# One semaphore a group instead of one a slot: how GpSimd passes on the landing of gathered rows in a recommender kernel

## The chip, the cores and the metric

The kernel runs on one core of a Trainium2 chip. The metric is the device time of one execution, in microseconds; the lower the better. TensorE (PE in the profile), VectorE (DVE), ScalarE (ACT), GpSimd (POOL) and SyncE (SP) each work off an instruction stream of their own and meet only at semaphores: an instruction waits until a semaphore has reached a value, and adds to another when it is done. A transfer adds 16 to its semaphore in all, and has landed when the 16 are there.

## The reference

2048 persons, each with a history of 100 user numbers. For each, the user's and the item's row are looked up, the history rows are weighed by their product with the user's row and summed, and the three rows of 128 go through two layers with batch norm and a gate.

```python
items_emb = item_table[items]
user_emb = user_table[users]
hist_emb = user_table[history_users]
scores = jnp.einsum('bhd,bd->bh', hist_emb, user_emb)
user_his_emb = jnp.einsum('bh,bhd->bd', scores, hist_emb)
x = jnp.concatenate([items_emb, user_his_emb, user_emb], axis=1)
x = _dice(_batchnorm(x @ W1 + b1, g1, be1), a1)
x = _dice(_batchnorm(x @ W2 + b2, g2, be2), a2)
return x @ W3 + b3
```

Indices beyond the table end are clamped, so many history entries mean the table's last row. The kernel counts those and gathers only the others.

## The kernel before, in words

The persons are sorted by how many of their entries are not the last row, and cut into 16 tiles of 128, one person a partition. For each tile VectorE sorts the indices to the front, so that a tile needs as many slots as its neediest person. A slot is one gather: GpSimd fetches, for each of the 128 partitions, one row of 128 floats (line 520, `gather`). All tiles' slots form one stream; here it is 432 gathers long.

The stream goes through a ring of 16 slots, in 4 groups of 4 (`RING`, `GROUPS`, `GROUP`). Each slot of the ring has a semaphore `landed[s]`, which its gather raises by 16. VectorE does not wait on these 16 semaphores. GpSimd waits on them, one after the other, and raises the one semaphore `arrived` by one for each (`relay`, lines 523 to 527); VectorE waits until `arrived` has the count it needs. GpSimd relays a group after it has issued the third gather of the next group. In the instruction stream a wait and the increment behind it are one instruction, so a relay of a group is four.

A group's way: GpSimd waits for the indices (`idx_ready`) and for the ring group to be free (`rows_free`), and issues four gathers. VectorE (`weigh`, lines 810 to 827) multiplies the group's rows by the user's row (line 812), sums (818), masks (822), and casts the indices of a later group (827). ScalarE (`scale_rows`, line 1237) scales the four rows by their scores; its fourth scale raises `rows_free`. TensorE (`add_rows`, line 1487) adds the four to the tile's sum. Each such product stands in the trace as two rows. A group in which two tiles meet is worked twice, once for each.

The last group of the last tile is different. VectorE's `weigh_end` (lines 830 to 841) takes it in three parts, by `END_PARTS = ((0, 2), (2, 1), (3, 1))`: slots 0 and 1, slot 2, slot 3, each with its own wait:

```python
hold(dve, arrived, g * GROUP + (j + n))
```

ScalarE scales each slot as its part is scored. TensorE has eight idle products ahead of that group (`keep_busy(8)`, line 1457), then adds its four rows, and ScalarE copies the sum out (`pooled_T`, line 1266). From there the tail follows: layer 1 of the last tile (line 1474), batch norm, layer 2 in chunks, the last product. In the tail GpSimd gathers nothing.

Of the kernel before, what the change touches and what calls it, by code (L numbers as in the profile page):

```python
# [18 lines left out]
GROUP = 4  # L19
GROUPS = 4  # L20
RING = GROUP * GROUPS
# [17 lines left out]
def recommender_kernel(nc, items, users, history, item_table, user_table, W1, b1, g1, be1, a1,  # L39
# [33 lines left out]
    with ExitStack() as ctx:  # L73
        def sb(name, shape, dt=F32):
            return ctx.enter_context(nc.sbuf_tensor(name, shape, dt))

        def sem(name):
            return ctx.enter_context(nc.semaphore(name))
# [88 lines left out]
        slot_idx = sb("slot_idx", [P, RING], I32)  # L167
# [137 lines left out]
        keys_cut = sem("keys_cut")  # L305
        sorted_out = sem("sorted_out")
        idx_ready = sem("idx_ready")
        landed = [sem(f"landed{j}") for j in range(RING)]
        arrived = sem("arrived")
        stream_over = sem("stream_over")  # L310
        user_set = sem("user_set")
# [75 lines left out]
        def hold(eng, semaphore, value):  # L387
            if not isinstance(value, int):
                eng.wait_ge(semaphore, value)
                eng.sem_inc(passed, 1)  # L390
            elif value > 0:
                eng.wait_ge(semaphore, value)

        def end_of(eng, t):

            return eng.value_load(ends[0:1, t + 1:t + 2], min_val=MIN_SLOTS * (t + 1), max_val=HIST * (t + 1))
# [61 lines left out]
        def _(pool):  # L458
# [59 lines left out]
            def gather(q, j):  # L518
                s = q * GROUP + j
                nc.gpsimd.indirect_dma_start(rows[:, s, :], None, user_table,  # L520
                                             bass.IndirectOffsetOnAxis(slot_idx[:, s:s + 1], 0)).then_inc(landed[s], 16)

            def relay(q, count):

                for j in range(GROUP):
                    pool.wait_ge(landed[q * GROUP + j], count)
                    pool.sem_inc(arrived, 1)  # L527

            for q in range(GROUPS):
                pool.wait_ge(idx_ready, q + 1)  # L530
                for j in range(GROUP):
                    gather(q, j)
                    if q and j == GROUP - 2:
                        relay(q - 1, 16)
            pool.wait_ge(plan_ready, 1)
            rings = (end_of(pool, TILES - 1) >> 4) + 1
            assert RING == 16
            with pool.Fori(1, rings) as r:
                for q in range(GROUPS):
                    hold(pool, idx_ready, GROUPS * r + (q + 1))  # L540
                    hold(pool, rows_free, GROUPS * r + (q - GROUPS + 1))
                    for j in range(GROUP):
                        gather(q, j)
                        if j == GROUP - 2:
                            if q:
                                relay(q - 1, 16 * r + 16)
                            else:
                                relay(GROUPS - 1, 16 * r)
            relay(GROUPS - 1, 16 * rings)
            pool.sem_inc(stream_over, 1)  # L550

            pool.wait_ge(bn_ready[0], 1)
# [1161 lines left out]
```

## Times and profile before

| | us |
|---|---|
| median of 3 runs | 751.94 |
| lowest, highest | 751.31, 752.42 |
| span of the profiled execution | 998.4 |
| GpSimd busy in it | 495.0 |
| TensorE busy in it | 659.4 |
| VectorE busy in it | 523.1 |
| ScalarE busy in it | 341.5 |

The profile gives no time of the profiled execution beside its span, and that span is a third longer than the timed runs. Times within the trace are counted from the span's start. The stream goes from 28.5 us to 812 us of the span, the tail from there to the end. A row of a view in time gives start, duration, engine, line, operation, and in brackets the engine's idle time before it and what ended it. Waits and increments are run by an engine's sequencer (POOLq is GpSimd's) and don't count as busy.

### The profile page before, as it was taken

Reading aid. Unit: us, or ns where it says so; the run is one execution under the profiler, and the core shown is the slowest. Engines: PE = TensorE matmul, PEld = TensorE weight load, DVE = VectorE, ACT = ScalarE, POOL = GpSimd, SP = SyncE. Lnnn points to the kernel's source line nnn. Section 1 sums busy time; section 2 is a strip of 40 time slices with the busy share of each in tenths; the row PEclk is TensorE's granted clock in tenths of the full one; section 3 lists DMA queues with packets and bytes.
Section 4 is the critical chain, followed back from the end, with each engine's and each line's share of the span. In section 5 each row is a group of like instructions: output and inputs, shape, how many; then the busy total and the mean of one; then the engine's idle time right before and its main releaser. Section 6 shows DMA issues by size and latency. Waiting matters only on the chain.

```text
span 998.4 us, 16415 instructions
## 1 busy us (share of the span) xinstructions
PE 659.4 (66%) x3753; PEld 616.1 (62%) x3753; DVE 523.1 (52%) x1353; ACT 341.5 (34%) x884; POOL 495.0 (50%) x561
## 2 busy tenths in 40 slices
PE   4564665648374655646567556755766479999998
PEld 4463565647364555646466555745665479888877
DVE  7633444335253535444445354554434537999758
ACT  3112222223131322223223222322223248777546
POOL 6646454564646363645554636555554534290036
PEclk8775575757667766667766767768676679999999
DMA  7112111111111111111111111111111110000000
GB/s 214 45 30 45 33 36 33 40 42 30 45 27 43 27 45 30 40 34 35 35 38 33 45 30 40 35 35 40 38 37 33 43 22 2 1 1 1 0 1 2
DMA packets 17237, 34.62 MB, mean 35 GB/s; under 512 B 8104, under 2 KB 8400, under 8 KB 17168
## 3 DMA queue, kind: packets, MB, share of 16 engines
q0 software_dynamic: 14208, 29.13, 11.9%
q1 hardware_dynamic: 2960, 4.67, 1.4%
q8 instruction: 32, 0.52, 0.2%
q14 instruction: 37, 0.30, 0.1%
HBM read 33.76 MB, written 0.01 MB: 34 GB/s over the span
## 4 chain that ended last, share of the span: by engine, by line
PE 46%; another core or an unknown queue 25%; issue 14%; ACT 6%; ACTq 4%; DVE 4%; PEld 0%; DVEq 0%; PEldq 0%
PE ps L1487 15%; PE ps L1546 10%; PE ps L1408 6%; PE ps L1424 4%; ACT scaled L1237 3%; ACTq L1237 2%; PE ps L1474 2%; PE ps L1497 1%; PE ps L1468 1%; PE ps L1561 1%; PE ps L1429 1%; PE ps L1644 1%; PE ps L1457 1%; ACT last_scaled L1247 1%
## 5 line engine op out<-in xcount | busy, mean ns | idle before, releaser
L520 POOL DMA_INDIRECT rows<-in_L_rec_user_table_dram,slot_idx x432 | 412.1, 954 | 374.3 <-ACT scaled L1237 236.6
L1487 PE MATMUL ps<-ident,scaled 128*128 128x128 f32 x984 | 211.6, 384 | 219.9 <-ACT scaled L1237 186.4
L1487 PEld LDWEIGHTS ps<-ident,scaled 128*128 128x128 f32 x984 | 188.8, 285 | 235.4 <-issue 234.5
L1237 ACT ACTIVATE scaled<-rows,work 128x128 f32 (+1 forms) x492 | 157.7, 392 | 253.8 <-remote 168.1
L812 DVE TENSOR_TENSOR prod<-rows,ps 128x512 f32<-128x512 f32 x122 | 83.7, 686 | 156.3 <-POOLq L527 78.3
L1408 PEld LDWEIGHTS ps<-wide,h 128*128 128x128 f32 x512 | 102.5, 299 | 36.5 <-issue 36.5
L1408 PE MATMUL ps<-wide,h 128*128 128x104 f32 x512 | 106.2, 385 | 27.1 <-issue 27.0
L689 DVE SCALAR_TENSOR_TENSOR h<-ps,col_no 128x1024 f32<-128x1024 f32 (+1 forms) x34 | 39.2, 1160 | 154.9 <-ACT ranked L1205 112.0
L1546 PE MATMUL ps<-h,w 128*128 128x256 f32 (+1 forms) x576 | 113.3, 356 | 1.0 <-DVE h L1042 1.0
L1546 PEld LDWEIGHTS ps<-h,w 128*128 128x128 f32 x576 | 99.6, 190 | 12.8 <-issue 1.2
L818 DVE TENSOR_REDUCE work<-prod 128x512 f32 (+1 forms) x122 | 83.7, 686 | 38.2 <-issue 20.5
L1224 ACT ACTIVATE h<-ps,par 128x128 f32<-128x128 f32 x128 | 36.4, 373 | 110.2 <-remote 103.9
L1468 PE MATMUL ps<-both_T,w 128*128 128x128 f32 x512 | 69.8, 292 | 4.4 <-issue 4.4
L1468 PEld LDWEIGHTS ps<-both_T,w 128*128 128x128 f32 x512 | 67.1, 210 | 4.5 <-issue 4.5
L1205 ACT ACTIVATE ranked<-ps 128x104 f32<-128x104 f32 x16 | 4.1, 258 | 152.7 <-remote 104.6
L1424 PE MATMUL ps<-wide,work 128*128 128x128 f32 x160 | 32.2, 306 | 28.0 <-issue 27.9
L556 POOL TENSOR_SCALAR h<-h,scale,shift 128x256 f32<-128x256 f32 (+1 forms) x29 | 22.2, 781 | 48.0 <-DVE h L1042 28.8
L822 DVE SCALAR_TENSOR_TENSOR work<-wide,ends_f,work (+1 forms) x122 | 27.3, 224 | 34.3 <-issue 18.0
L1424 PEld LDWEIGHTS ps<-wide,work 128*128 128x128 f32 x160 | 25.4, 212 | 24.0 <-issue 23.8
L1424 PE MATMUL ps<-wide 128*128 128x128 f32 x160 | 35.9, 379 | 4.8 <-DVE wide L697 4.8
L1424 PEld LDWEIGHTS ps<-wide 128*128 128x128 f32 x160 | 33.9, 299 | 4.9 <-issue 4.9
L1497 PE MATMUL ps<-ident,last_scaled 128*128 128x128 f32 x32 | 12.7, 500 | 32.1 <-ACT last_scaled L1247 27.4
(217 smaller groups left out, 805.2 us busy)
## 6 DMA issues: line engine op xcount, KB each, us to landing
rows<-in_L_rec_user_table_dram,slot_idx POOLq DMA_INDIRECT x432
w<-in_L_rec_W_dram SPq DMA_DIRECT2D x1, 2048.0 KB, 18.0
w<-in_L_rec_W_dram SPq DMA_DIRECT2D x1, 1536.0 KB
h<-in_r_history_users_dram SPq DMA_DIRECT2D x2, 400.0 KB, 3.5
wide<-in_L_rec_user_table_dram,own_idx POOLq DMA_INDIRECT x5
wide<-in_L_rec_item_table_dram,own_idx POOLq DMA_INDIRECT x5
last_row<-in_L_rec_user_table_dram SPq DMA_DIRECT2D x1, 64.0 KB
last_item<-in_L_rec_item_table_dram SPq DMA_DIRECT2D x1, 64.0 KB
```

The costliest lines, as they stand in the source:

```text
L520: nc.gpsimd.indirect_dma_start(rows[:, s, :], None, user_table, bass.IndirectOffsetOnAxis(slot_idx[:, s:s + 1], 0)).then_inc(landed[s], 16)
L689: nc.vector.scalar_tensor_tensor(places[:, of, j, :], rank.rearrange("p (m j) -> p m j", j=2)[:, of, j].unsqueeze(2).to_broadcast(shape), ...
L812: nc.vector.tensor_tensor(prod[:, :, :], rows[:, at, :], user_now.unsqueeze(1).to_broadcast([P, GROUP, D]), ALU.mult).then_inc(multiplied, 1)
L818: nc.vector.tensor_reduce(raw[:, pair], prod[:, :, :], AX_X, ALU.add).then_inc(dotted, 1)
L822: nc.vector.scalar_tensor_tensor(score[:, pair], slot_no[:, bass.ds(g * GROUP, GROUP)], bound, raw[:, pair], op, ALU.mult).then_inc(scored, 1)
L1224: nc.scalar.activation(h1[:, m, t * P:(t + 1) * P], l1_ps[:, m, :], ACT.Identity, bias=b1c[:, m:m + 1]).then_inc(l1_kept, 1)
L1237: nc.scalar.activation(scaled[:, j, :], rows[:, bass.ds((g & (GROUPS - 1)) * GROUP + j, 1), :], ACT.Copy, scale=score[:, bass.ds(g * GROUP ...
L1408: mm = nc.tensor.matmul(rows_ps, places[:, m, j, :], people[:, 2 * m + j, :], start=(j == 0 and m == 0), stop=(j == 1 and m == M1 - 1), sk ...
L1424: return nc.tensor.matmul(of, own_places[i][:, s, :], own_rows[i][:, s, :], start=(i == 0 and s == 0), stop=(i == 1 and s == OWN_SLOTS - 1 ...
L1468: nc.tensor.matmul(l1_ps[:, m, :], w1[:, k, m * P:(m + 1) * P], both_T[:, of:of + P], start=(k == 0 and m == blocks.start), stop=False, sk ...
L1487: mm = nc.tensor.matmul(pooled_ps, scaled[:, j, :], ident[:, :], start=False, stop=False, skip_group_check=True)
L1546: mm = nc.tensor.matmul(l2_ps[c % 2][:, o, 0:w], w2[:, k, o * P:(o + 1) * P], h1[:, k, chunk(c)], start=(k == 0), stop=(k == M1 - 1))
```

## The change

The 16 semaphores `landed` become four, one a group. The four gathers of a group all raise the same one, by 64 in all. GpSimd waits once for the 64 (times the number of rounds) and raises `arrived` by four at once. `arrived` has the same value as before whenever a whole group is passed on. The place of the relay among the gathers is the same, and no other engine's instructions change; lines below 523 move up by one.

```diff
-        landed = [sem(f"landed{j}") for j in range(RING)]
+        landed = [sem(f"landed{q}") for q in range(GROUPS)]
...
-                                             bass.IndirectOffsetOnAxis(slot_idx[:, s:s + 1], 0)).then_inc(landed[s], 16)
-
-            def relay(q, count):
-
-                for j in range(GROUP):
-                    pool.wait_ge(landed[q * GROUP + j], count)
-                    pool.sem_inc(arrived, 1)
+                                             bass.IndirectOffsetOnAxis(slot_idx[:, s:s + 1], 0)).then_inc(landed[q], 16)
+
+            def relay(q, rounds):
+
+                pool.wait_ge(landed[q], rounds * (16 * GROUP))
+                pool.sem_inc(arrived, GROUP)
...
-                                relay(q - 1, 16 * r + 16)
+                                relay(q - 1, r + 1)
                             else:
-                                relay(GROUPS - 1, 16 * r)
-            relay(GROUPS - 1, 16 * rings)
+                                relay(GROUPS - 1, r)
+            relay(GROUPS - 1, rings)
```

GpSimd's instructions for the second group of a round, before. The rows leave out instructions that only wait or raise a semaphore; what they waited for stands behind the next instruction shown.

```order
L389 REGISTER_ALU [waits idx_ready]
L520 DMA rows<-in_L_rec_user_table_dram,slot_idx 128x128 [waits rows_free]
L520 DMA rows<-in_L_rec_user_table_dram,slot_idx 128x128 x2
L526 REGISTER_ALU
L520 DMA rows<-in_L_rec_user_table_dram,slot_idx 128x128 [waits landed0,landed1,landed2,landed3]
```

The same place now.

```order
L389 REGISTER_ALU [waits idx_ready]
L520 DMA rows<-in_L_rec_user_table_dram,slot_idx 128x128 [waits rows_free]
L520 DMA rows<-in_L_rec_user_table_dram,slot_idx 128x128 x2
L525 ISA
L520 DMA rows<-in_L_rec_user_table_dram,slot_idx 128x128 [waits landed0]
```

Four waits have become one ahead of the group's fourth gather, and the register instruction that works out the awaited value has become a fused one (ISA), in this group of the four alone.

GpSimd at the end of the stream, before: the end of the loop, the last relay, and the first operation of the tail (`normalise`, line 556).

```order
L520 DMA rows<-in_L_rec_user_table_dram,slot_idx 128x128 [waits landed8,landed9,landed10,landed11]
L538 ISA
L538 COMPARE_AND_BRANCH
L526 ISA
L556 TENSOR_SCALAR h<-h,scale,shift 128x128 [waits landed12,landed13,landed14,landed15,bn_ready1]
```

The same place now.

```order
L520 DMA rows<-in_L_rec_user_table_dram,slot_idx 128x128 [waits landed2]
L537 ISA
L537 COMPARE_AND_BRANCH
L525 ISA
L555 TENSOR_SCALAR h<-h,scale,shift 128x128 [waits landed3,bn_ready1]
```

The last group, slots 12 to 15 of the ring, was passed on by four instructions that stand behind all gathers; now by one.

## Rows read from the trace of the kernel before

**Rows 1.** The page: the span, and the gathers among the grouped lines (busy, mean; idle).
```profile
span 998.4 us, 16415 instructions
...
L520 POOL DMA_INDIRECT rows<-in_L_rec_user_table_dram,slot_idx x432 | 412.1, 954 | 374.3 <-ACT scaled L1237 236.6 <-issue 111.8 <-DVE slot_idx L827 15.1
```

**Rows 2.** View of line 520: ns least/median/most, first and last start in us.
```profile
L520 POOL DMA_INDIRECT rows<-in_L_rec_user_table_dram,slot_idx x432: 942/947/1440, 28.5 to 808.4; - x144
```

**Rows 3.** GpSimd in time, from 786 us: one group's four gathers.
```profile
786.47 0.95 POOL L520 DMA_INDIRECT rows<-in_L_rec_user_table_dram,slot_idx  x1 [4.22 <-ACT scaled L1237]
787.72 0.95 POOL L520 DMA_INDIRECT rows<-in_L_rec_user_table_dram,slot_idx  x1 [0.30 <-issue]
788.97 0.95 POOL L520 DMA_INDIRECT rows<-in_L_rec_user_table_dram,slot_idx  x1 [0.30 <-ACT scaled L1237]
790.22 0.95 POOL L520 DMA_INDIRECT rows<-in_L_rec_user_table_dram,slot_idx  x1 [0.31 <-issue]
```

**Rows 4.** The waits: who waited for whom, us in all, times, longest.
```profile
ACT scaled L1237 <- remote: 168.1, 21, 9.7
```

**Rows 5.** The engines' busy time in the tail, 823 to 998 us.
```profile
core 0: us, PE busy (x) PEld busy (x) DVE busy (x) ACT busy (x) POOL busy (x), PEclk, DMA share, GB/s
823.00:998.00 175.00, 166.94 (x998) 150.24 (x998) 144.03 (x241) 121.55 (x170) 65.69 (x89) 1.00 0.00 1
```

**Rows 6.** View of line 527, all relays; who waited for it (us, times).
```profile
L527 POOLq EVENT_SEMAPHORE  x432: 17/17/708, 31.1 to 812.2; - x144
...
  DVE prod L812: 91.9, 35
```

**Rows 7.** The same from 787 to 788 us: first and last of four.
```profile
L527 POOLq EVENT_SEMAPHORE  x4: 17/17/17, 787.3 to 787.6; - x4
```

**Rows 8.** The same at the end: last but one group; last group; its middle two.
```profile
L527 POOLq EVENT_SEMAPHORE  x4: 17/17/17, 804.0 to 805.9; - x4
...
L527 POOLq EVENT_SEMAPHORE  x4: 17/17/17, 807.1 to 812.2; - x4
...
L527 POOLq EVENT_SEMAPHORE  x2: 17/17/17, 808.6 to 810.2; - x2
```

**Rows 9.** GpSimd in time: the last two gathers.
```profile
807.10 0.95 POOL L520 DMA_INDIRECT rows<-in_L_rec_user_table_dram,slot_idx  x1 [0.31 <-DMA rows<-in_L_rec_user_table_dram,slot_idx]
808.35 0.94 POOL L520 DMA_INDIRECT rows<-in_L_rec_user_table_dram,slot_idx  x1 [0.30 <-issue]
```

**Rows 10.** VectorE in time: a group after a relay; the stream's last two groups.
```profile
787.91 0.69 DVE L812 TENSOR_TENSOR prod<-rows,ps 128x512 f32<-128x512 f32 x1 [2.84 <-POOLq L527]
...
812.24 1.65 DVE L805 BATCH_NORM_STATS2 stats<-h 128x6 f32<-128x128 f32 x8 [9.04 <-ACT h L1224]
...
814.42 0.69 DVE L812 TENSOR_TENSOR prod<-rows,ps 128x512 f32<-128x512 f32 x1 [0.32 <-issue]
...
816.32 0.22 DVE L822 SCALAR_TENSOR_TENSOR work<-wide,ends_f,work  x1 [0.28 <-DVE work L818]
...
817.29 0.42 DVE L835 TENSOR_TENSOR prod<-rows,ps 128x256 f32<-128x256 f32 x1 [0.65 <-issue]
...
818.80 0.29 DVE L835 TENSOR_TENSOR prod<-rows,ps 128x128 f32<-128x128 f32 x1
...
820.04 0.29 DVE L835 TENSOR_TENSOR prod<-rows,ps 128x128 f32<-128x128 f32 x1
```

**Rows 11.** ScalarE in time: four scales of a group; the last slot's scale.
```profile
817.43 1.28 ACT L1237 ACTIVATE scaled<-rows,work 128x128 f32 x4 [3.28 <-PE ps L1487]
...
821.38 0.40 ACT L1237 ACTIVATE scaled<-rows,work 128x128 f32 x1 [0.28 <-DVE work L840]
```

**Rows 12.** TensorE in time at the end: sums of rows, layer 1, idle products.
```profile
810.45 2.05 PE L1487 MATMUL ps<-ident,scaled 128*128 128x128 f32 x8 [6.16 <-issue]
812.29 3.62 PE L1468 MATMUL ps<-both_T,w 128*128 128x128 f32 x16
...
818.69 1.06 PE L1487 MATMUL ps<-ident,scaled 128*128 128x128 f32 x8
819.58 1.95 PE L1457 MATMUL ps<-ident 128*128 128x128 f32 x16
```

More of the change, by code:

```diff
@@ L533, in _ @@
                     if q and j == GROUP - 2:
-                        relay(q - 1, 16)
+                        relay(q - 1, 1)
             pool.wait_ge(plan_ready, 1)
```

## The prediction

> **What bounds the kernel now.** I read the grouped lines first, then the waits, then GpSimd's own rows in time, and last the end of the stream on four engines.
>
> The grouped lines put the row gathers on GpSimd at the head [rows 1]: 432 of them, 412.1 us busy and 374.3 us idle before them, 236.6 us of that until ScalarE frees a ring group. Compared with the times, this needs care: the profiled execution's span is 998.4 us [rows 1] and the median of the runs is 751.94 us. The page gives no other time of the profiled execution, so I work from its span and have to say where 246 us went. The view of the gather line [rows 2] has its first start at 28.5 and its last at 808.4: 431 steps in 779.9 us. Where nothing blocks, a step is 1.25 us (starts 786.47, 787.72, 788.97 and so on [rows 3]), and 431 x 1.25 = 538.8 us. So 241.1 us of the span lie in longer steps, nearly all of them the waits on the ring [rows 1]; ScalarE in turn waits 168.1 us for a release that the view can't name, 21 times, up to 9.7 us [rows 4]. 998.4 - 241.1 = 757.3 us. That is within 1% of what the runs take, so I read the timed runs as ones in which GpSimd gathers at its own pace of 1.25 us almost without a break, and the long ring waits as something of the profiled execution. From 823 us on the tail is bound by TensorE (166.9 of 175.0 us busy [rows 5]), and the change touches nothing in it.
>
> **The change, part by part.**
>
> *The relays within the stream.* 432 instructions of wait and increment become 108. One is 17 ns [rows 6], and four in a row took from 787.3 to 787.6 [rows 7], so a group with all four slots in hand is passed on about 0.29 us (three steps of 0.1 us) earlier. 324 x 0.1 = 32 us would be the gain if they stood on GpSimd's path. They don't. In program order those four stand between the group's third and fourth gather, which started at 788.97 and 790.22, and they ran while the first was still at work; the step over them is 1.25 us like the two before it [rows 3, 7]. The sequencer runs ahead of the engine and does the relays under a gather. So: 0 on the gathers' pace. If that cover were gone, the bound is 108 groups x 0.29 = 31 us gained; below zero there is one register instruction that becomes a fused one in one of four groups, tens of ns under the same cover.
>
> *VectorE's wait for a full group.* In every group but the last tile's last one VectorE waits for all four slots. When slot 3 is the one that lands last, one wait for 64 ends when the fourth of the old waits ended: 0. When all four are there before GpSimd gets to them, VectorE gets them 0.29 us sooner. The trace has 35 waits of VectorE for a relay, 91.9 us [rows 6]. With the stream held to GpSimd's 1.25 us, a group that VectorE gets 0.29 us sooner ends nothing sooner, since the next gather was not waiting for it. I take 0; the bounds are 0 and 35 x 0.29 = 10 us gained.
>
> *The last group of the last tile.* Here lies the cost. The function weigh_end takes that group in three parts (slots 0 and 1, slot 2, slot 3), each waiting for its own count of arrivals. Before, the counts come one by one as slots land: the last relays stand at 807.1, 808.6, 810.2 and 812.2 [rows 8]. Now the count jumps by four when the last slot is in. On VectorE part 1 starts at 817.29, part 2 at 818.80, part 3 at 820.04 [rows 10]: 1.50 us and 1.24 us, with the sequencer's work. In a run where the stream ends at the landings, the old order hides both: part 1 from 808.6 to 810.1, before slot 2 lands at 810.2; part 2 until 811.4, before slot 3 lands at 812.2. (The group before has landed at 805.9 [rows 8], so VectorE is free: it needs 817.29 - 814.42 = 2.87 us from one group's start to the next part's [rows 10].) Only part 3 follows the last landing. After the change all three do: 1.50 + 1.24 = 2.75 us more (820.04 - 817.29), and from there ScalarE's last scale, TensorE's last product and pooled_T follow one after another [rows 10, 11], so the end moves by the same.
>
> Two things trim it. If the slots landed 1.25 us apart, as they are gathered [rows 9], and not up to 2.0 us apart as in rows 8, part 3 would have been held up by part 2 before: 2.75 - 0.25 = 2.5 us. And TensorE has eight idle products (line 1457) to do before this group. With the group before landed at 805.9, its chain of 0.3 us until the first operation [rows 7, 10], 2.1 us of VectorE and 1.3 us of scales [rows 10, 11], it starts them at about 810.2. They take 1.95 us at the higher clock [rows 12], so it is waiting long before slot 3's scale ends at 812.5 + 1.34 + 0.40 = 814.2. At the lower clock they take about 3.6 us, as 16 rows of line 1468 did (3.62 us [rows 12]); then the first three slots' products end at 815.3, TensorE is 1.1 us late already, and the change costs 2.75 - 1.1 = 1.65 us. The products just before the end ran at the higher clock (1.06 and 1.95 us [rows 12]), so I stay near the top: 2.7 us, bounds 1.65 and 2.75.
>
> *Sum.* 0 + 0 + 2.7 = 2.7 us. Against the profiled span: 757.3 us less the 7.5 us by which VectorE's part 3 came late there (820.04, against the last landing at 812.2 plus 0.3 us from a relay at 787.6 to the operation at 787.91 [rows 7, 10]) is 749.8 us, 2.1 us under the median; that rest I can't place, so I add the sum to the median itself: 751.94 + 2.7 = 754.6 us.
>
> *A rule against the change.* Rows 8 show what an own semaphore per slot gives: four separate landings over 5.1 us. The Trainium skill, "DMA: Bandwidth & Descriptors", section "Why a DMA increments its semaphore by 16 and not by 1", says that with two transfers in flight on one semaphore a count short of the full sum doesn't tell which has landed, and asks for one semaphore per slot in flight. By that rule a shared count of 64 is usable and one of 32 is not, so the early parts can't be had back by a smaller wait: the sum is 2.7 us; were a count of 32 to stand for slots 0 and 1, part 1 could go ahead and it would be 1.24 us.
>
> **The rivals.**
>
> *No change.* VectorE comes so late at the last group that all its slots are there anyway. The trace itself shows that: part 1 starts at 817.29, 5.1 us after the last landing [rows 8, 10]. Any lateness of 2.75 us or more makes the loss zero: 751.9 us. Against it: the lateness is that of a VectorE which sat 9.0 us before line 805 behind a late ScalarE [rows 10], in one of the stalls that the timed runs seem to lack. If the lateness were in the timed runs too, they would take some 757 us by the sum above, not 752.
>
> *Faster.* The relays are on the path after all, at the ends of ring waits: GpSimd gets a freed group, starts a gather, passes on the group before, and VectorE waits for just that, as at 787.6 [rows 7, 10]. Each such turn is worth 0.29 us. It decides from ten turns on (10 x 0.29 = 2.9 us against 2.7 us). One per tile, 16, gives 4.6 us: 751.94 + 2.7 - 4.6 = 750.0 us; all 35 gives 744.5 us. For it: 35 such waits in the trace. Against it: they stand behind ring waits, and the times leave room for hardly any.
>
> *Slower still, by TensorE's clock.* Now TensorE sits idle some 2.7 us longer, with single products in between, before the products that follow pooled_T. After 6.16 us without work eight rows of line 1487 took 2.05 us, later ones 1.06 us [rows 12]. If the 16 rows of line 1474 fell to the lower clock as well, they would take some 1.7 us more (3.62 - 1.95 for 16 rows [rows 12]): 756.3 us. The Trainium skill, "TensorE: Matmul & The Clock Gate", section "HAM oscillation — how this bites in real kernels", names idle gaps as what costs the clock; by it this rival's sum would hold, by the ungated rows the 2.7 us.
>
> **How the numbers follow.** What a measurement of this kernel can tell from no change is about 0.2%, 1.5 us. The lost early parts: 0.58, at 753.6 to 754.9 us, likeliest 754.6. No change: 0.24. Faster: 0.10. Slower by the clock: 0.08. So slower by over 0.2% has 0.66, within 0.2% 0.24, faster 0.10. The range goes from 751.0 us, which takes in most of "no change", to 755.8 us, short of the clock's 756.3 us; the forecast's own range is 753.6 to 755.0 us.
>
> **What would show it.** Relay rows fall from 432 to 108; the step of unblocked gathers stays at 1.25 us, also over a relay; the last relay row is one instead of four. If the step fell below 1.25 us across a relay, the first term is wrong. The three parts' own starts stay 1.50 and 1.24 us apart. The profiled execution may hide the loss: if VectorE reaches the last group late there, as now, the span can stay or fall (fewer instructions recorded, shorter turns at the ring) while the timed runs grow. I am wrong if the timed runs stay within 1.5 us or fall. If a kernel with the new relays in the stream and the old ones for the last group alone were as slow as the change, the loss would lie elsewhere.

## The result, and the profile after

The changed kernel takes **755.33 us** (median of 5 runs, 753.78 to 756.41), the kernel before 751.94 us. The ratio is 1.0047 with a 95% interval of 1.0033 to 1.0062: 3.5 us slower, between 2.5 and 4.7. The forecast was 754.6 us, in a range of 751.0 to 755.8.

The profiled execution of the changed kernel has none of the long waits that filled the one of before. The page's span and gathers, which answer to [rows 1]:

```profile
span 753.6 us, 16091 instructions
...
L520 POOL DMA_INDIRECT rows<-in_L_rec_user_table_dram,slot_idx x432 | 411.4, 952 | 133.3 <-issue 117.6
```

The view of the gather line, which answers to [rows 2] (ns least/median/most, first and last start):

```profile
L520 POOL DMA_INDIRECT rows<-in_L_rec_user_table_dram,slot_idx x432: 940/945/1440, 24.9 to 566.6; - x144
```

From first to last gather it is 541.7 us, 431 steps of 1.257 us: GpSimd gathers at its own pace almost without a break, as the prediction read the timed runs. The relays [rows 6, 8] in the same trace:

```profile
L526 POOLq EVENT_SEMAPHORE  x108: 17/17/17, 32.5 to 570.1; - x108
...
  DVE prod L811: 111.2, 53
```

There are 108 of them now, and the last, at 570.1 us, is the only one of the last group. What follows it on VectorE (start, duration, engine, line, operation, and in brackets the idle time before it and what ended it) answers to the end of [rows 10]:

```profile
570.48 0.42 DVE L834 TENSOR_TENSOR prod<-rows,ps 128x256 f32<-128x256 f32 x1 [3.79 <-POOLq L526]
571.05 0.42 DVE L837 TENSOR_REDUCE work<-prod 128x256 f32 x1
571.65 0.22 DVE L839 SCALAR_TENSOR_TENSOR work<-wide,ends_f,work  x1 [0.18 <-DVE work L837]
571.98 0.29 DVE L834 TENSOR_TENSOR prod<-rows,ps 128x128 f32<-128x128 f32 x1
...
573.21 0.29 DVE L834 TENSOR_TENSOR prod<-rows,ps 128x128 f32<-128x128 f32 x1
```

VectorE waits 3.79 us for the one relay and then works off all three parts, 1.50 and 1.23 us apart. TensorE at the same place, for [rows 12], from the eight idle products to layer 1's pooled products:

```profile
568.76 3.33 PE L1456 MATMUL ps<-ident 128*128 128x128 f32 x16
572.89 0.75 PE L1486 MATMUL ps<-ident,scaled 128*128 128x128 f32 x4 [0.80 <-ACT scaled L1236]
573.87 0.46 PE L1486 MATMUL ps<-ident,scaled 128*128 128x128 f32 x2 [0.23 <-ACT scaled L1236]
575.02 0.49 PE L1486 MATMUL ps<-ident,scaled 128*128 128x128 f32 x2 [0.69 <-ACT scaled L1236]
575.96 3.68 PE L1473 MATMUL ps<-pooled_T,w 128*128 128x128 f32 x16 [0.46 <-ACT pooled_T L1265]
```

The 16 rows of line 1473 took 3.68 us. The windows view of that stretch shows why (the number after POOL's is the granted clock):

```profile
core 0: us, PE busy (x) PEld busy (x) DVE busy (x) ACT busy (x) POOL busy (x), PEclk, DMA share, GB/s
575.90:579.50 3.60, 3.54 (x17) 3.54 (x18) 0.89 (x4) 2.03 (x6) 0.00 (x0) 0.53 0.01 2
```

A granted clock of 0.53 is the lower of TensorE's two levels, 1.2 GHz in place of 2.4, for nearly the whole stretch.

### The profile page after: what moved, and what is told of

Its sections match the earlier page's. It is cut to its first block, busy times and chain, and to the rows that moved or that the text cites. A ratio compares the mean times of both kernels' runs of the same rounds, so it can differ in the third digit from the quotient of the medians.

```text
span 753.6 us, 16091 instructions
## 1 busy us (share of the span) xinstructions
PE 578.8 (77%) x3753; PEld 543.6 (72%) x3753; DVE 520.9 (69%) x1353; ACT 343.4 (46%) x884; POOL 494.9 (66%) x561
## 4 chain that ended last, share of the span: by engine, by line
POOL 29%; issue 24%; PE 23%; DMA 13%; DVE 6%; ACT 2%; POOLq 2%; DVEq 1%; ACTq 0%; PEldq 0%
POOL rows L520 29%; PE ps L1545 13%; DMA rows<-in_L_rec_user_table_dram,slot_idx 13%; PE ps L1560 1%; PE ps L1386 1%; PE ps L1486 1%; PE ps L1473 1%; PE ps L1643 1%; PE ps L1629 1%; DVE prod L811 1%; PE ps L1456 1%; DVE work L817 1%; ACT wide L1347 1%; PE ps L1652 1%; PE ps L1407 0%
## 5 line engine op out<-in xcount | busy, mean ns | idle before, releaser
L1486 PE MATMUL ps<-ident,scaled 128*128 128x128 f32 x984 | 175.2, 331 | 126.8 <-ACT scaled L1236 126.6
L1486 PEld LDWEIGHTS ps<-ident,scaled 128*128 128x128 f32 x984 | 154.3, 228 | 140.4 <-issue 136.6
L811 DVE TENSOR_TENSOR prod<-rows,ps 128x512 f32<-128x512 f32 x122 | 83.5, 684 | 118.0 <-POOLq L526 111.2
L1407 PE MATMUL ps<-wide,h 128*128 128x104 f32 x512 | 77.1, 317 | 0.0
L1407 PEld LDWEIGHTS ps<-wide,h 128*128 128x128 f32 x512 | 76.0, 236 | 0.0
L1467 PE MATMUL ps<-both_T,w 128*128 128x128 f32 x512 | 62.4, 275 | 0.0
L1467 PEld LDWEIGHTS ps<-both_T,w 128*128 128x128 f32 x512 | 59.7, 192 | 0.0
L1423 PE MATMUL ps<-wide 128*128 128x128 f32 x160 | 34.1, 364 | 4.8 <-DVE wide L696 4.8
L1423 PEld LDWEIGHTS ps<-wide 128*128 128x128 f32 x160 | 31.9, 283 | 4.9 <-issue 4.9
L1473 PE MATMUL ps<-pooled_T,w 128*128 128x128 f32 x256 | 34.2, 291 | 0.5 <-ACT pooled_T L1265 0.5
L1473 PEld LDWEIGHTS ps<-pooled_T,w 128*128 128x128 f32 x256 | 33.1, 209 | 0.7 <-ACT pooled_T L1265 0.7
```

What stands on the lines that cost most here:

```text
L811: nc.vector.tensor_tensor(prod[:, :, :], rows[:, at, :], user_now.unsqueeze(1).to_broadcast([P, GROUP, D]), ALU.mult).then_inc(multiplied, 1)
L1407: mm = nc.tensor.matmul(rows_ps, places[:, m, j, :], people[:, 2 * m + j, :], start=(j == 0 and m == 0), stop=(j == 1 and m == M1 - 1), sk ...
L1423: return nc.tensor.matmul(of, own_places[i][:, s, :], own_rows[i][:, s, :], start=(i == 0 and s == 0), stop=(i == 1 and s == OWN_SLOTS - 1 ...
L1467: nc.tensor.matmul(l1_ps[:, m, :], w1[:, k, m * P:(m + 1) * P], both_T[:, of:of + P], start=(k == 0 and m == blocks.start), stop=False, sk ...
L1473: mm = nc.tensor.matmul(l1_ps[:, m, :], w1[:, 1, m * P:(m + 1) * P], pooled_T[:, :], start=False, stop=True, skip_group_check=True)
L1486: mm = nc.tensor.matmul(pooled_ps, scaled[:, j, :], ident[:, :], start=False, stop=False, skip_group_check=True)
```

## The experiments

Theory A was that of the prediction: the loss is in the last group, whose first two parts can no longer be worked off while slot 3 is still under way. Theory B put it in the stream, in the relays or in four gathers that raise one semaphore. Every ratio below is to the kernel before, timed beside on the same chip.

**before_again: the kernel before, unchanged.**

> The kernel before, unchanged, for the bound of what a comparison can tell and for a second profile. Both theories: 751.9 us, ratio 1.000 within 0.2%. The profile after had a span of 753.6 us with no gather held up by more than 1.8 us; if this profile comes out as free of stalls, theory A (VectorE worked off the early slots of the last group while the later ones landed) says that VectorE's part 1 at line 835 starts about 2.3 us before the last relay and only part 3 behind it, so that the last scale of ScalarE ends some 2.0 us behind the last relay, where after it ended 4.9 us behind (574.96 against 570.1). Theory B (the loss is in the stream) says that the parts stand after the last relay here too, and that the gathers' steps differ.

Measured: 751.07 us, ratio 1.0000 (0.9991 to 1.0009). Its profile has a span of 750.6 us in place of 998.4, so the 241 us of long ring waits belonged to that one profiled execution, and there is now a clean trace of before. The view of its gathers:

```profile
L520 POOL DMA_INDIRECT rows<-in_L_rec_user_table_dram,slot_idx x432: 940/944/1612, 24.2 to 567.7; - x144
```

The view of its relays from 560 us on:

```profile
L527 POOLq EVENT_SEMAPHORE  x9: 17/17/17, 560.1 to 571.8; - x9
```

VectorE in time at its last group:

```profile
568.43 0.42 DVE L835 TENSOR_TENSOR prod<-rows,ps 128x256 f32<-128x256 f32 x1 [0.71 <-POOLq L527]
...
569.94 0.29 DVE L835 TENSOR_TENSOR prod<-rows,ps 128x128 f32<-128x128 f32 x1
...
572.03 0.29 DVE L835 TENSOR_TENSOR prod<-rows,ps 128x128 f32<-128x128 f32 x1 [0.97 <-POOLq L527]
```

Parts 1 and 2 are done before slot 3 lands (part 1 starts 3.4 us ahead of the last relay, where 2.3 us was expected), and part 3 waits 0.97 us for it: it starts 0.2 us behind the last relay. After the change it starts 3.1 us behind (573.21 against 570.1). On TensorE in time, the pooled products:

```profile
574.78 2.05 PE L1474 MATMUL ps<-pooled_T,w 128*128 128x128 f32 x16 [0.46 <-ACT pooled_T L1266]
```

The same stretch in the windows view:

```profile
574.70:576.70 2.00, 1.92 (x17) 1.92 (x18) 0.73 (x4) 1.51 (x3) 0.00 (x0) 1.00 0.00 0
```

At the full clock, 1.00, they take 2.05 us. So the 3.0 us between the two spans can be laid out whole (each trace is one execution):

| us | before_again | after | difference |
|---|---|---|---|
| start of the first gather | 24.2 | 24.9 | +0.7 |
| to the last gather's start | 543.5 | 541.7 | -1.8 |
| to the last relay | 4.1 | 3.5 | -0.6 |
| to part 3's start | 0.2 | 3.1 | +2.9 |
| to the pooled products' start | 2.75 | 2.75 | 0 |
| their 16 rows | 2.05 | 3.68 | +1.6 |
| to the end of the span | 173.8 | 174.0 | +0.2 |

The first row is a scatter between executions (24.2 to 25.1 us in the traces of the experiments, whatever the kernel), and so is the third (the last landing stood 3.5 to 4.1 us behind its gather). The other rows are taken up one by one.

**last_by_slot and end_waits_for_all: only one half of the change each.** The first is the change, with old relays for ring group 3; the second is the kernel before, with only the early parts taken away.

```diff
...
+                                                 landed[q] if q < GROUPS - 1 else landed_by_slot[j], 16)
...
-                pool.wait_ge(landed[q], rounds * (16 * GROUP))
-                pool.sem_inc(arrived, GROUP)
+                if q == GROUPS - 1:
+                    for j in range(GROUP):
+                        pool.wait_ge(landed_by_slot[j], rounds * 16)
+                        pool.sem_inc(arrived, 1)
+                else:
+                    pool.wait_ge(landed[q], rounds * (16 * GROUP))
+                    pool.sem_inc(arrived, GROUP)
```

> The changed kernel, but ring group 3 keeps a semaphore for each slot and is passed on slot by slot, in the stream and at its end; groups 0 to 2 are passed on with one wait and one increment of four. Theory A (the loss is the last group's early parts): 751.9 us, within 0.2% of the kernel before, since the last group of the stream is a group 3. Theory B (the loss is in the stream's relays or in four gathers raising one semaphore): three quarters of the 3.4 us stay, 754.5 us.

```diff
-                    hold(dve, arrived, g * GROUP + (j + n))
+                    hold(dve, arrived, g * GROUP + GROUP)
```

> The kernel before, with one edit: each of the three parts of the last group waits for the whole group's count, all relays as before. Theory A: as slow as the change, 755.3 us (754.6 by the prediction's sum). Theory B: 751.9 us, as before.

Measured: last_by_slot 750.78 us, ratio 0.9998 (0.9988 to 1.0008); end_waits_for_all 755.86 us, ratio 1.0070 (1.0056 to 1.0085). Giving the last group its own semaphores back removes the loss; taking away the early parts alone brings it, and more. Theory A holds, and B falls as the cause of the loss. (last_by_slot is also the fastest version that was run, with three semaphores more than the change, but no faster than before within its interval; none beats both kernels.) In end_waits_for_all the clock fell too, after a wait of 2.11 us (TensorE in time):

```profile
568.96 2.04 PE L1457 MATMUL ps<-ident 128*128 128x128 f32 x16
573.11 1.55 PE L1487 MATMUL ps<-ident,scaled 128*128 128x128 f32 x6 [2.11 <-ACT scaled L1237]
575.09 0.80 PE L1487 MATMUL ps<-ident,scaled 128*128 128x128 f32 x2 [0.42 <-ACT scaled L1237]
576.35 3.78 PE L1474 MATMUL ps<-pooled_T,w 128*128 128x128 f32 x16 [0.46 <-ACT pooled_T L1266]
```

Its windows view has a granted clock of 0.50 there:

```profile
576.30:580.00 3.70, 3.65 (x17) 3.66 (x18) 0.89 (x4) 2.04 (x5) 0.00 (x0) 0.50 0.01 2
```

**relays_twice: four idle relays more a group.**

```diff
...
                     pool.sem_inc(arrived, 1)
+                for j in range(GROUP):
+                    pool.wait_ge(landed[q * GROUP + j], count)
+                    pool.sem_inc(relayed_again, 1)
```

> The kernel before, with four more instructions of wait and increment behind each relay, on a semaphore that nobody waits for; 432 more in all. Theory A with relays under the gathers' cover: 751.9 us within 0.2%, and a gather step of 1.25 us. Rival (relays are on GpSimd's path at each turn of the ring): 0.29 us a turn, 4.6 us more for 16 turns (756.5), 10 us more for 35 (762.1); wholly uncovered 31 us more (783).

Measured: 752.75 us, ratio 1.0015 (1.0006 to 1.0024), some 1.1 us slower. It is neither free nor the 4.6 us of the rival. The stream went from 543.5 to 544.6 us, by the view of its gathers:

```profile
L521 POOL DMA_INDIRECT rows<-in_L_rec_user_table_dram,slot_idx x432: 940/944/1607, 24.2 to 568.8; - x144
```

GpSimd in time shows where 0.7 us of that lies. First before_again:

```profile
289.04 0.94 POOL L520 DMA_INDIRECT rows<-in_L_rec_user_table_dram,slot_idx  x1 [0.30 <-issue]
290.99 0.94 POOL L520 DMA_INDIRECT rows<-in_L_rec_user_table_dram,slot_idx  x1 [1.00 <-DVE slot_idx L827]
```

Then relays_twice:

```profile
289.74 0.94 POOL L521 DMA_INDIRECT rows<-in_L_rec_user_table_dram,slot_idx  x1 [0.30 <-issue]
292.09 0.94 POOL L521 DMA_INDIRECT rows<-in_L_rec_user_table_dram,slot_idx  x1 [1.41 <-DVE slot_idx L831]
```

Right behind a relay one gather waits 1.00 us in place of 0.30 us, and 1.41 us with doubled relays. The same happens once more, near 536 us, in both. It happens at the same two gathers in all four traces of kernels with a semaphore for every slot, and in none of the eight others, where the gathers here go on in steps of 1.25 us (after_again):

```profile
288.92 0.94 POOL L520 DMA_INDIRECT rows<-in_L_rec_user_table_dram,slot_idx  x1 [0.30 <-issue]
290.16 0.94 POOL L520 DMA_INDIRECT rows<-in_L_rec_user_table_dram,slot_idx  x1 [0.30 <-issue]
```

Two times 0.70 us make 1.4 of the 1.8 us in the table's second row. Over all traces the stream takes 542.6 to 543.5 us in the three kernels with the old relays (relays_twice aside) and 541.5 to 542.6 us in the six with the new ones alone: 1.1 us between the means, and the ranges touch.

**after_again, busy_14, end_in_one: is the low clock part of the change?** The second and third change one line of the changed kernel each:

```diff
-                    keep_busy(8)
+                    keep_busy(14)
```

```diff
-END_PARTS = ((0, 2), (2, 1), (3, 1))
+END_PARTS = ((0, 4),)
```

> The changed kernel, unchanged, so that it is timed beside the three others. Both theories: 755.3 us, ratio to before 1.0047 within its interval. The profile should again show the 16 rows of layer 1's pooled products (line 1473) at a granted clock near 0.5 and about 3.7 us long if the low clock belongs to the change; 2.05 us, as in the kernel before, if it was an accident of that execution.

> The changed kernel with 14 idle products instead of 8 ahead of the last group, 28 rows instead of 16. Theory (the longer wait of TensorE costs the clock of the 16 rows of line 1473, 3.68 us against 2.05): the idle products end at about 572.3 us of the span where they run at the higher clock, 0.4 us before the first scale of the last group ends, and the 1.6 us come back: 753.7 us. Rival (the low clock has nothing to do with the wait): 755.3 us, or 755.9 us where the idle products run at the lower clock themselves and hold up the last group's products.

> The changed kernel with the last group worked in one part of four slots instead of three parts. Theory (in the change the parts follow each other behind the last landing, so that cutting them only costs): from part 1's start to the last scale's end it was 4.48 us in three parts; a whole group in one took 3.84 us in the same trace (564.46 to 568.30), so 0.6 us less, 754.7 us. Rival (the cut still hides ScalarE's scales): 755.3 us or more.

Measured: after_again 755.05 us, ratio 1.0046 (1.0033 to 1.0059), the change's result once more; busy_14 752.86 us, 1.0018 (1.0010 to 1.0027); end_in_one 752.68 us, 1.0016 (1.0006 to 1.0027). The pooled products in after_again, on TensorE in time:

```profile
575.50 2.05 PE L1473 MATMUL ps<-pooled_T,w 128*128 128x128 f32 x16 [0.46 <-ACT pooled_T L1265]
```

The same in busy_14, with the idle products and the first wait behind them:

```profile
568.89 3.38 PE L1456 MATMUL ps<-ident 128*128 128x128 f32 x28
573.35 0.80 PE L1486 MATMUL ps<-ident,scaled 128*128 128x128 f32 x4 [1.07 <-ACT scaled L1236]
...
576.42 3.68 PE L1473 MATMUL ps<-pooled_T,w 128*128 128x128 f32 x16 [0.46 <-ACT pooled_T L1265]
```

The windows view of the two stretches, after_again's first:

```profile
575.50:577.50 2.00, 2.00 (x18) 2.00 (x18) 0.81 (x4) 1.45 (x2) 0.00 (x0) 1.00 0.00 0
```

```profile
576.40:580.00 3.60, 3.58 (x17) 3.58 (x18) 0.89 (x4) 1.96 (x4) 0.00 (x0) 0.53 0.01 2
```

So the clock falls in some executions and not in others. Each profiled execution has a time of its own in the runs: after's took 755.33 us (low clock), after_again's 753.28 (full clock, the fastest of its five). busy_14's took 756.17 with the low clock, and its other 11 runs 752.06 to 753.48. Of the change's ten runs seven lie at 755.05 or above and three at 753.28 to 754.04. Six idle products more brought 11 of 12 runs into the change's lower bunch or under it: 753.7 us was expected, 752.86 came. The rival, by which nothing is gained, falls. But the one trace of busy_14 doesn't show how the gain comes about. Its 28 idle rows, at the full clock, ended at 572.27 us, where the change's 16, mostly at the lower one, had ended at 572.09; the wait behind them is not shorter (1.07 us against 0.80), and the clock fell all the same. That the other 11 runs kept the clock is argued from their times, and so is which of the change's runs lost it.

end_in_one gained 2.4 us where 0.6 was expected. Its trace has the full clock; what the one part itself is worth is seen on VectorE in time:

```profile
570.44 0.69 DVE L834 TENSOR_TENSOR prod<-rows,ps 128x512 f32<-128x512 f32 x1 [3.80 <-POOLq L526]
```

And on ScalarE:

```profile
572.85 1.28 ACT L1236 ACTIVATE scaled<-rows,work 128x128 f32 x4 [4.65 <-DVE work L839]
```

From part 1's start to the last scale's end it is 3.69 us (570.44 to 572.85 + 1.28) against 4.48 in the change. That is 0.8 us; the remaining 1.6 us are as much as the low clock costs, but one trace can't show that the other executions kept the clock too.

**last_by_slot_busy: idle products where the early parts are kept.** Three more, between the last group's third and fourth slot:

```diff
                     elif end:
+                        if t == TILES - 1:
+                            keep_busy(3)
                         pe.wait_ge(end_scaled, t + 1)
```

> The kernel last_by_slot with three idle products more, between the third and the fourth slot of the last group, where TensorE was idle for 1.0 to 1.3 us. Theory (a low clock at the pooled products takes 1.6 us in some executions of the kernel before too, and so makes its times fall into two bunches, near 750.8 and near 752.4 us): the upper bunch gets thinner, median 750.5 us. Rival (nothing to gain there): 750.8 us, ratio to before 0.9998.

Measured: 751.48 us, ratio 0.9999 (0.9990 to 1.0008). Nothing gained. Three of its 11 runs still lie above 752.3 us, and its profile, of one of these (752.35 us), has the pooled products at 2.05 us: the upper bunch of these times isn't the low clock at that place.

**old_relays_busy_14 and one_part_busy_14.** The first joins the edits of end_waits_for_all and busy_14 on the kernel before, the second those of end_in_one and busy_14 on the changed one.

> The kernel before's relays, with all three parts of the last group waiting for the whole group, and 14 idle products instead of 8: as busy_14, but with the old relays. Theory (the old relays lengthen the stream: from the first to the last gather's start 541.7 us in the four traces with new relays, 542.6 and 543.5 us in two with the old): 1.3 us over busy_14's 752.86, 754.2 us, and a stream of 542.6 to 543.5 us. Rival (relays cost nothing in the stream, as the prediction had it): 752.9 us, and a stream of 541.7 us.

> The changed kernel with the last group in one part and 14 idle products instead of 8. Theory (both what the cut costs when it hides nothing, 0.6 us, and the low clock at line 1473 are taken away): 752.3 us, with the 16 rows of line 1473 at 2.05 us and no time over 753.5 us; still not under the kernel before, since the early parts' work stays behind the last landing. Rival (end_in_one had already got rid of the low clock, so 14 idle products give nothing): 752.7 us, as end_in_one.

Measured: old_relays_busy_14 755.82 us, ratio 1.0046 (1.0032 to 1.0060); one_part_busy_14 753.37 us, ratio 1.0011 (1.0001 to 1.0021). With the first, four kernels whose parts all wait for the whole group make a square:

| ratio to before | 8 idle products | 14 idle products |
|---|---|---|
| a semaphore a slot | 1.0070 (1.0056 to 1.0085) | 1.0046 (1.0032 to 1.0060) |
| a semaphore a group | 1.0047 (1.0033 to 1.0062) | 1.0018 (1.0010 to 1.0027) |

Each column falls by 0.0023 to 0.0028 with the group semaphores (1.7 to 2.1 us), each row by 0.0024 to 0.0029 with the idle products. So the new relays gain, and the idle products gain; in the left column, though, the two intervals overlap. old_relays_busy_14 has 755.82 us where 754.2 was expected, with a stream of 543.2 us as expected. Its trace has the pooled products at the full clock (2.05 us), so its loss of 3.5 us (2.4 to 4.5) comes without the new relays and, in that execution, without the low clock: what is left in it is the early parts (and six idle products more).

one_part_busy_14 missed what was expected, 752.3 us and no time over 753.5: four of its 11 runs are over that. Its trace has the pooled products at the full clock, as end_in_one's had with eight idle products, and its ratio is end_in_one's within the intervals, as the rival had it.

**idle_incs: the new relay, with as many instructions as the old.**

```diff
...
                 pool.sem_inc(arrived, GROUP)
+                for _ in range(GROUP - 1):
+                    pool.sem_inc(idle_incs, 1)
```

> The changed kernel, with three increments of an unused semaphore behind each relay, without a wait: as many relay instructions as before (432), but one wait for a group. Theory (the number of instructions in GpSimd's stream sets where its sequencer stands still, and so lengthens the stream): from the first to the last gather's start 542.6 to 543.5 us as with the old relays, with two steps of some 1.9 us right behind a relay's gather, and 1.2 us over the changed kernel: 756.3 us, ratio 1.0062. Rival (it is the old relays' four waits): 541.7 us from first to last, no such steps, 755.1 us, ratio 1.0046.

Measured: 755.34 us, ratio 1.0041 (1.0027 to 1.0055): as the change. The first of the two long steps would stand here, behind the relay's gather, and is not there (GpSimd in time):

```profile
290.19 0.94 POOL L521 DMA_INDIRECT rows<-in_L_rec_user_table_dram,slot_idx  x1 [0.30 <-issue]
291.44 0.94 POOL L521 DMA_INDIRECT rows<-in_L_rec_user_table_dram,slot_idx  x1 [0.30 <-issue]
```

Nor is the second. So as many instructions don't bring these two steps back. By the view of its gathers the stream was 542.6 us, as the theory had it, 0.9 us longer than the change's, but through three other steps (idle 0.70, 0.47 and 0.68 us in place of 0.30, in this one trace), and the time doesn't show that:

```profile
L521 POOL DMA_INDIRECT rows<-in_L_rec_user_table_dram,slot_idx x432: 939/945/1492, 25.1 to 567.7; - x144
```

Nor do four waits on the slots' own semaphores bring the steps by themselves. last_by_slot passes on group 3 with four such waits, and the first of the two places is a relay of group 3; the step there is 1.25 us (GpSimd in time):

```profile
288.92 0.95 POOL L521 DMA_INDIRECT rows<-in_L_rec_user_table_dram,slot_idx  x1 [0.30 <-issue]
290.17 0.94 POOL L521 DMA_INDIRECT rows<-in_L_rec_user_table_dram,slot_idx  x1 [0.30 <-issue]
```

It has one long step elsewhere, at the turn of a round, where no relay stands, and last_by_slot_busy has one at the same gather:

```profile
546.46 0.95 POOL L521 DMA_INDIRECT rows<-in_L_rec_user_table_dram,slot_idx  x1 [0.30 <-issue]
548.26 0.95 POOL L521 DMA_INDIRECT rows<-in_L_rec_user_table_dram,slot_idx  x1 [0.85 <-issue]
```

So far as these traces tell, the places go with the kernel's instructions and not with the execution; what sets them stays open.

## Why the prediction was right, step by step

*The reading of the profile.* That the 241 us of long steps belonged to the one profiled execution, and that the timed stream runs at GpSimd's pace, is shown: before_again's span is 750.6 us, and a gather's step 1.25 us. The prediction left open whether the profile after would hide the loss behind a late VectorE; it didn't, since VectorE wasn't late there.

*The last group of the last tile, 2.75 us, taken as 2.7.* Right in mechanism and size: part 3 starts 2.9 us later behind the last relay, the parts stand 1.50 and 1.23 us apart as forecast, and everything behind them moved by the same. The early parts carry the loss: kept (last_by_slot) they leave none, and taken away alone they bring it (end_waits_for_all, and at the full clock old_relays_busy_14). The trims didn't occur: before, part 2 was out of the way 0.97 us before slot 3 came, and after, the idle products had ended at 572.1 us, 0.8 us before they could have held up the last group, although they ran mostly at the lower clock. No run waits for a part of a shared count, so the prediction's 1.24 us for that is neither shown nor refuted.

*The relays within the stream, 0.* Mis-sized. They gain something: the stream was 541.7 us in the change against 543.5 us in before_again (1.1 us between the means of all traces), and the square gives 1.7 and 2.1 us, each known to about 1.5. The step over a relay is 1.25 us almost everywhere, as the prediction had it, and the shorter ring turns of the "faster" rival are not what gains. What the old relays lose lies at two gathers of 432, which the prediction could not see. In last_by_slot, three quarters of whose relays are new, the time doesn't show a gain (0.2 us, from -0.6 to 0.9), so the size stays rough, and why just these two gathers wait stays open.

*VectorE's wait for a full group, 0.* Nothing speaks against it: at the stream's products (line 812, now 811) VectorE waited for a relay 53 times and 112.0 us in before_again, 53 times and 111.2 us after. No run tests it apart.

*The clock, a rival with a chance of 0.08 and a price of 1.7 us.* This was too small a chance: it happens. The 16 rows took 3.40 to 3.78 us in place of 2.05, 1.4 to 1.7 us more, in three of the four traces whose last group waits whole, is worked in three parts and has eight idle products ahead (after, end_waits_for_all and idle_incs, and not after_again), and in none of the four whose early parts go ahead. The prediction argued from the full clock just before the end [rows 12], in an execution in which VectorE came late, so that TensorE had no wait there. The Trainium skill, "TensorE: Matmul & The Clock Gate", section "HAM oscillation — how this bites in real kernels", names idle gaps of TensorE as what costs the clock; its case is one long wait for a transfer behind every burst of products, so it doesn't say that waits as short as these, with products between them, are enough, and the prediction's "by it this rival's sum would hold" went further than that section. The traces agree in part: from the idle products to the pooled ones the waits add up to 1.95 to 2.99 us in the four traces that lost the clock (the three and busy_14) and to 0.46 to 2.12 us in the eight that kept it. But after and after_again had the same waits to within 0.1 us (0.80 and 0.74, 0.23 and 0.23, 0.69 and 0.69), and only one of them lost the clock. What decides it in an execution stays open.

*The sum.* 2.7 us were forecast and 3.5 us (2.5 to 4.7) came. The early parts' term was right by its mechanism. That the sum came so near is in part luck: two terms that its sum left at nothing have opposite signs, some -1 to -2 us for the relays, and +1.6 us for the clock, by the times in most executions. With the early parts' 2.9 us they make some 2.5 to 3.5 us where the clock falls, which the interval holds.

## What to carry to other kernels

A count that is raised in steps is worth more than its instructions where someone downstream works on the steps: before several arrivals are joined in one signal, look for the consumer that waits for less than the whole, here three lines at the end of the last tile, and leave the fine signal there. A delay just ahead of matrix products can cost more than itself: price the products behind it at both clock levels, with a chance for each, and time a version with more idle products ahead of the wait. Here six more gained 1.8 and 2.2 us, though no trace shows how.

## What the runs showed of the hardware that was not expected

Two profiled executions of one and the same kernel had spans of 998.4 and 750.6 us; the time of the second in the runs was 752.33 us. Before stalls in a profile are explained, it is worth holding its span against the times. GpSimd's increments without a wait cost nothing that could be measured: 324 of them more left the ratio at 1.0041 (1.0027 to 1.0055), where the change had 1.0046 and 1.0047. Waits that are met already cost little: 432 more, each with an increment, 1.1 us (0.5 to 1.8), 2.5 ns each; nearly everywhere the gathers' step over them stayed 1.25 us, so they lay beneath a running gather.
